# Edge counts kept on chip and turned tile by tile in attention, with six reorderings elsewhere

**Profile.** One profiled execution on the slowest core, in us unless ns is written; L12 is line 12 of the kernel. 1 busy time (PEld: TensorE's weight loads), 2 busy tenths in 40 slices (PEclk: granted clock), 3 DMA queues, 4 the chain that ended last, 5 costly groups with the idle time before them and its releaser, 6 DMA issues. The chain is left out here.

```text
span 1570.5 us, 16956 instructions
## 1 busy us (share of the span) xinstructions
PE 1349.9 (86%) x6086; PEld 1051.6 (67%) x6087; DVE 746.0 (47%) x1178; ACT 403.5 (26%) x587; POOL 86.0 (5%) x108
## 2 busy tenths in 40 slices
PE   0999945999937999939999999989888999949958
PEld 0777734877833444428888888868667888839946
DVE  5999616777551110135442222274555444443563
ACT  6212336666431101012131111131121000033320
POOL 0000002111011111010010000000000000000000
PEclk9999987999958999969999999999999999969979
DMA  4100192432248769756663333375454444273006
GB/s 173 41 28 28 63 294 70 133 126 97 104 184 338 251 250 337 279 207 212 219 250 134 119 138 139 109 283 207 161 214 168 141 139 135 89 290 140 0 14 211
DMA packets 87572, 255.73 MB, mean 163 GB/s; under 512 B 7123, under 2 KB 34259, under 8 KB 79050
## 3 DMA queue, kind: packets, MB, share of 16 engines
q1 hardware_dynamic: 74346, 206.16, 37.4%
q0 software_dynamic: 10560, 39.85, 6.9%
q10 hardware_dynamic: 2592, 8.72, 1.5%
HBM read 174.61 MB, written 80.09 MB: 162 GB/s over the span
## 5 line engine op out<-in xcount | busy, mean ns | idle before, releaser
L131 PE MATMUL sage_ps_acc<-w_sage,sage_feat_t 128*128 128x512 f32 x1920 | 451.0, 394 | 5.0 <-DVE w_sage L1499 3.3
L131 PEld LDWEIGHTS sage_ps_acc<-w_sage,sage_feat_t 128*128 128x128 f32 x1920 | 362.2, 190 | 81.3 <-DVE w_sage L1499 5.0
L1783 PE MATMUL sage_ps_acc<-neighbours,sage_counts 128*128 128x512 f32 x800 | 187.1, 392 | 4.9 <-DVE neighbours L1525 2.7
L1783 PEld LDWEIGHTS sage_ps_acc<-neighbours,sage_counts 128*128 128x128 f32 x800 | 151.4, 190 | 37.3 <-DVE neighbours L1525 3.1
L131 PE MATMUL attend_ps_h<-hidden_split,attend_weights 128*128 128x512 f32 x600 | 148.1, 407 | 0.0
L554 PE MATMUL hidden_ps_h<-w_gnn,hidden_normed_t 128*128 128x512 f32 x480 | 136.8, 415 | 0.0
L131 PEld LDWEIGHTS attend_ps_h<-hidden_split,attend_weights 128*128 128x128 f32 x600 | 116.0, 195 | 28.0
L1209 PE MATMUL expert_ps_y<-expert_w_t,expert_hidden_t 128*128 x192 | 86.7, 605 | 8.6 <-issue 8.6
L554 PEld LDWEIGHTS hidden_ps_h<-w_gnn,hidden_normed_t 128*128 128x128 f32 x480 | 84.1, 191 | 13.1
L2174 PE MATMUL ffn_ps_ring<-ffn_q_t,ffn_w_gu 128*128 128x418 f32 (+1 forms) x432 | 87.9, 360 | 1.5 <-DVE ffn_q_t L1972 1.5
L1192 PE MATMUL expert_ps_hidden<-expert_w_t,expert_rows_t 128*128 x192 | 85.9, 601 | 2.4 <-DMA expert_w_t<-in_L_ffn_W 2.4
(11 more groups left out here) (280 smaller groups left out, 1556.8 us busy)
## 6 DMA issues: line engine op xcount, KB each, us to landing
expert_w_t<-in_L_ffn_W SPq DMA_DIRECT2D x16, 2048.0 KB, 12.8
sage_feat_t<-nodes_t_dram SPq DMA_DIRECT2D x30, 1024.0 KB, 5.6
sage_counts_raw<-turned_dram SPq DMA_DIRECT2D x20, 640.0 KB, 4.7
sage_four<-x_dram SPq DMA_DIRECT2D x20, 512.0 KB, 3.6
x_dram<-sage_four SPq DMA_DIRECT2D x20, 512.0 KB, 5.7
nodes_t_dram<-sage_feat_t SPq DMA_DIRECT2D x10, 1024.0 KB, 4.9
nodes_t_dram<-sage_pair SPq DMA_DIRECT2D x10, 1024.0 KB, 5.7
ffn_x<-x_dram SPq DMA_DIRECT2D x20, 512.0 KB, 4.5
```

What stands on the lines that cost most here:

```text
L131: last = pe.matmul(out[:, a:b], left(l, k), right(r, k)[:, a:b], start=start and n == 0, stop=stop and n == 2)
L1783: last = pe.matmul(ps_acc[:, q % 3, a:a + HALF], left[:, j, :], nodes[:, j, r, a:a + HALF], start=start, stop=stop)
```

**Old kernel.**

| what | value |
|---|---|
| time, median of 3 runs | 1573.0 us (1570.63 to 1574.85) |
| the profiled execution's own time; its span | 1572.11 us; 1570.5 us |
| TensorE matmuls (PE) busy | 1349.9 us, 86% |
| VectorE (DVE) busy | 746.0 us, 47% |
| ScalarE (ACT) busy | 403.5 us, 26% |
| GpSimd (POOL) busy | 86.0 us, 5% |
| DMA moved | 255.73 MB |

**Reference program.**

```python
x = x + gat(layernorm(x), W, a, src, dst)            # graph attention
x = x + moe(layernorm(x), ...)                       # 8 experts, top 1
x = x + sage(layernorm(x), src, dst, ...)            # two SAGE layers, mean of neighbours
x = x + quantised_ffn(layernorm(x), ...)             # 4-bit weights, 16-bit activations

def gat(x, W, a, src, dst):
    h = x @ W
    e = exp(-leaky_relu((h @ a_l)[src] + (h @ a_r)[dst], 0.1))
    rowsum = segment_sum(e, src)
    return elu(segment_sum(e[:, None] * h[dst], src) / (rowsum[:, None] + 1e-5))
```

**Change tried.** The counts stay in SBUF until attention ends. Attention turns them itself: the two first tiles as a whole through the PSUM banks of the products, and the others in three groups between the parts of the products, through one bank that the spread sides use too (`ps_side`). The turned form that the SAGE layers need is stored during attention. The degrees come from sums on GpSimd and ten small matmuls. The hidden layer is cut into 9 parts a tile instead of 10.

Six other orders change: the stages of attention on each engine (row sums, the splitting of h, the scores); in the expert phase, the first loads and the splitting of the next phase's weights; in the SAGE phase, the turns of the first layer amid the products, the low parts ahead of the quantising, the weights split in fewer pieces before the last tile, and some loads; in the feed-forward phase, the input tiles in eight places instead of three.

```diff
 def graph_hidden_phase(...):
-    PARTS = 10
+    PARTS = 9
...
-            sp.wait_ge(s_added, U)
-            for t in range(T):
-                sp.wait_ge(s_flipped, GROUPS * t + GROUPS)
-                sp.dma_start(g.counts_dram[t], blocks[t % 2]).then_inc(s_counts_out[t % 2], 16)
-                sp.dma_start(g.turned_dram[t]..., graph.counts[:, :, t * P:(t + 1) * P]).then_inc(s_turned_out, 16)
-            sp.wait_ge(s_turned_out, 16 * T)
...
-                    for f in flips_at(t, i):
-                        flip(f)
...
 def attention_phase(...):
+        ps_side = ps("ps_side", [P, HALF])
+        ps_left = ps_side[:, 0:P]
+        ps_whole = ps_h[:].rearrange("p a d -> p (a d)")[:, 0:T * P]
...
-                sp.dma_start(counts[:, p], g.counts_dram.rearrange("j p n -> p j n")[:, :, ds(t * P, P)]).then_inc(s_counts[p], 16)
...
+            def store_turned(t, p, m):
+                if isinstance(t, int) and t == 0:
+                    for j in range(T):
+                        sp.dma_start(g.turned_dram[j]..., counts[:, :, j * P:(j + 1) * P]).then_inc(s_turned_out, 16)
...
-            pipeline(dve, T, [(diagonal, 0), (invert, 4), (low, 2), (finish, 4), (pad, 2), (leak, 1), (h_lows_first, 1), (h_lows_rest, 2), (route, 5)])
+            pipeline(dve, T, [(diagonal, 0), (invert, 4), (score, 6), (sum_up, 2), (finish, 4), (at_first(h_lows, 1, 2), 2), (at_first(h_lows, 7, T), 3),
+                              (low, 2), (at_first(h_lows, 2, 5), 2), (sum_up_first, 3), (route, 6), (pad, 2), (at_first(h_lows, 0, 1), 1), (leak, 1),
+                              (at_first(h_lows, 5, 7), 2)])
...
+            for t in range(1, T):          # GpSimd, after the last weigh
+                pool.tensor_tensor(counts[:, 0, 0:T * P], counts[:, 0, 0:T * P], counts[:, t, 0:T * P], ALU.add).then_inc(s_summed, 1)
...
+                    act.activation(many[:, p, a:b, :].rearrange("p j c -> p (j c)"), ps_side[:, 0:(b - a) * P], ACT.Copy).then_inc(s_flipped, 1)
...
-            pipeline(act, T, [(elu_parts, 4), (high, 2), (h_highs_rest, 2), (add_sides, 1), (h_highs_first, 1), (root, 4), (exponent, 1), (h_highs_some, 1),
-                              (exps_of, 5), (take_turned, 4)])
+            pipeline(act, T, [(at_first(h_highs, 7, T), 3), (elu_parts, 4), (take_flip(0), 1), (exps_of, 6), (take_turned, 5),
+                              (at_first(take_whole, 1), 2), (at_first(h_highs, 1, 2), 2), (high, 2), (at_first(h_highs, 2, 5), 2), (take_flip(1), 1), (root, 4), (take_flip(2), 1),
+                              (at_first(h_highs, 0, 1), 1), (add_sides, 1), (at_first(take_whole, 0), 1), (at_first(h_highs, 5, 7), 2), (exponent, 1)])
...
+                    pe.wait_ge(s_sums, t + 1)
+                    if group:
+                        pe.wait_ge(s_flipped, GROUPS * t + group)
+                    for j in range(a, b):
+                        block = counts[:, t, j * P:(j + 1) * P]
+                        last = pe.transpose(ps_side[:, (j - a) * P:(j - a + 1) * P], block, g.ident[:])
+                    last.then_inc(s_flip, 1)
...
-            pipeline(pe, T, [(attend, 3), (gate, 5), (turn, 4), (left, 0)])
+            spread(0, 0)
+            flip_whole(0)
+            flip_whole(1)
+            spread(1, 1)
+            pipeline(pe, T, [(attend(0), 3), (flip(0), 1), (attend(1), 3), (flip(1), 1), (attend(2), 3), (flip(2), 1), (attend(3), 3), (left, 1), (attend(4), 3),
+                             (row_sum, 3), (degrees, 4), (turn, 4), (gate, 5)], unrolled=True)
...
 def expert_phase(...):
             sp.dma_start(w1_t[:, 0], ...).then_inc(s_w1[0], 16)
-            for k in range(4):
-                load_w_next(k)
             sp.dma_start(w2_t[:, 0], ...).then_inc(s_w2[0], 16)
             load(1, 1, 0)
+            for k in range(4):
+                load_w_next(k)
+            load(2, 0, 1)
+            load(3, 1, 1)
             for k in range(4, K):
                 load_w_next(k)
...
-            pipeline(act, S, [(take_turned, 0), (w_highs_rest, 1), (take_hidden_t, 2), (store, 3)], pairs)
+            pipeline(act, S, [(take_turned, 0), (take_hidden_t, 2), (store, 3), (w_highs_some, 3), (w_highs_rest, 5)], pairs)
...
 def sage_phase(...):
             for t in range(1, T):
+                if t >= 2:
+                    low(2 * T + t - 2, w_turned)
                 if t < WT:
                     quantise(t)
                 if t == T - 1:
-                    w_lows(3, 0, 6)
+                    w_lows(3, 0, 3)
                 keep(1, t)
-                low(2 * T + t - 1, w_turned)
...
-            for s in range(T + 1):
-                if s < T:
-                    turn_feat(s)
-                if s:
-                    multiply(0, s - 1, s - 1, q_near(0, s - 1))
+            turn_feat(0)
+            for t in range(T - 1):
+                multiply(0, t, t, q_near(0, t), lambda: turn_feat(t + 1))
+            multiply(0, T - 1, T - 1, q_near(0, T - 1))
...
 def feed_forward_phase(...):
+    PLACES = 8
+        places = [x3[:, c, :] for c in range(SLOTS)] + [up_flat[:, c * D:(c + 1) * D] for c in range(3)] + [sig_flat[:, c * D:(c + 1) * D] for c in range(2)]
...
-            load_x3(0)
-            load_x3(1)
+            for t in range(4):
+                load_x3(t)
             load_w(0)
-            load_x3(2)
-            for c in range(1, KI):
-                load_w(c)
+            load_x3(4)
+            load_x3(5)
+            load_w(1)
+            load_x3(6)
+            load_x3(7)
```

More of the change, by code:

```diff
@@ L557, in multiply @@
                         ins.then_inc(s_h, 1)
[L559 to L567, removed]
             turn(0, 0)
@@ L577, in _, with attention_phase @@
                         turn(t + 1, i - 4)
-                    for f in flips_at(t, i):
-                        flip(f)
-def attention_phase(nc, g, x, w_gate, b_gate, h, nodes):
+def attention_phase(nc, g, counts, x, w_gate, b_gate, h, nodes):
     T, K, D, X, N = g.T, g.K, g.D, g.X, g.N
@@ L589, in attention_phase @@
         order = sb("order", [P, X])
-        counts = sb("counts", [P, 2, T, P])
+        many = sb("many", [P, 2, T, P])
         diag = sb("diag", [P, 2, P])
-        sums = sb("sums", [P, T, P])
         leaky = sb("leaky", [P, 2, T, P])
@@ L617, in attention_phase @@
         ps_turn = ps("ps_turn", [P, D])
-        ps_left = ps("ps_left", [P, P])
+        ps_side = ps("ps_side", [P, HALF])
+        ps_left = ps_side[:, 0:P]
+        ps_whole = ps_h[:].rearrange("p a d -> p (a d)")[:, 0:T * P]
         ps_small = ps("ps_small", [P, HALF])
         ps_rowsum, ps_logits = ps_small[:, 0:1], ps_small[:, X:2 * X]
+        FLIPS = [(j, min(j + 4, T)) for j in range(0, T, 4)]
+        GROUPS = len(FLIPS)
+        assert GROUPS == 3 and T == 10
         s_h_high = sem("s_h_high")
@@ L699, in pad, with row_sums, sum_up, sum_up_first @@
                     dve.memset(x_t[:, p, :], 0.0).then_inc(s_x_pad, 1)
+            def row_sums(p):
+                dve.tensor_reduce(total[:, p, :], leaky[:, p].rearrange("p j c -> p c j"), AX, ALU.add).then_inc(s_total, 1)
+            def sum_up(t, p, m):
+                if not (isinstance(t, int) and t < 2):
+                    dve.wait_ge(s_product, t + 3)
+                    row_sums(p)
+            def sum_up_first(t, p, m):
+                if isinstance(t, int) and t == 0:
+                    for first in (0, 1):
+                        dve.wait_ge(s_product, first + 3)
+                        row_sums(first)
             def low(t, p, m):
-                dve.wait_ge(s_product, t + 3)
-                dve.tensor_reduce(total[:, p, :], leaky[:, p].rearrange("p j c -> p c j"), AX, ALU.add).then_inc(s_total, 1)
                 dve.wait_ge(s_high, t + 1)
@@ L801, in add_sides, with take_flip, take, take_whole @@
                 act.wait_ge(s_leaky, t + 1)
+                if not isinstance(t, int) or t >= 2:
+                    act.wait_ge(s_weights, t - 1)
+                    act.wait_ge(s_total, t - 1)
                 for j in range(T):
-                    ins = act.activation(sums[:, j, :], ps_left[:], ACT.Identity, bias=g.sides[:, j, 1:2])
+                    ins = act.activation(leaky[:, p, j, :], ps_left, ACT.Identity, bias=g.sides[:, j, 1:2])
                 ins.then_inc(s_sums, 1)
+            def take_flip(group):
+                def take(t, p, m):
+                    if isinstance(t, int) and t < 2:
+                        return
+                    a, b = FLIPS[group]
+                    act.wait_ge(s_flip, GROUPS * t + group + 1)
+                    act.wait_ge(s_product, t + 1)
+                    act.activation(many[:, p, a:b, :].rearrange("p j c -> p (j c)"), ps_side[:, 0:(b - a) * P], ACT.Copy).then_inc(s_flipped, 1)
+                return take
+            def take_whole(t):
+                act.wait_ge(s_flip, GROUPS * t + GROUPS)
```

(98 more changed lines are left out.)

167 lines of the change are left out of this document (75 added, 92 removed).

**Forecast.** With TensorE busy for 86% of the span, only its waits or removable work counted: -15 - 6 - 6 - 9 - 4 = -40 us, 36 taken, giving 1537 us, 8 times in 10 between 1514 and 1562 us.

**Outcome.** New time over old: 0.976, so faster.

The changed kernel took 1535.41 us, the median of 4 runs (1532.22 to 1538.25), against 1573.39 us for the kernel before (now of four runs): a ratio of 0.976, 95% interval 0.9734 to 0.9786, or 38.0 us less. The profiled execution took 1538.25 us, its span is 1536.6 us.

The account below looks back on a forecast made before the run.

Parts of the forecast that it names:

- five terms: Whole kernel: attention -15, experts -6, start of SAGE -6, low parts -9, last stage -4; sum -40 us, 36 taken.
- low parts moved "ahead of the quantising": SAGE stage: of 13.5 us of waits for low parts behind the quantising, 9 us should go.
- Attention, predicted at -15 us: Hidden layer to attention: counts no longer turned, stored and read back there; about -15 us for the stage.
- the hidden layer ended 21.7 us earlier (17 predicted): Hidden layer: ends about 14 us earlier without the turning, some 17 us with the barrier's waits for stores or degrees.
- the ramp: Start of attention: 20.6 us from first diagonals to first weighted products, to lose perhaps 5 us.
- the transposes between the products: Attention: ten transposes in each of eight tiles cost 12 us, less some 5 us of waits removed.
- The expert phase, predicted at -6 us: Expert stage: first rows wait 9.2 us for a gather, the second product 8.6 us; 6 us of these counted.
- The start of the SAGE phase, predicted at -6 us: SAGE start: first two turns wait 18.6 us; the second no longer stands ahead of the first product, worth 6 us.
- The last stage, predicted at -4 us: Last stage: turns wait 8.7 us on the previous low part and more on loads; 4 us gained.
- its tail: End of the last stage: stays bound by matmuls and gains nothing.
- The feared waits on the PSUM bank: Attention: flips and spread sides share one bank; TensorE might wait about 2 us at three groups in eight tiles, 48 us.
- the strongest way to end slower: Attention: 48 us of shared-bank waits for ScalarE, kernel about 1585 us; slower by over 0.3% given 0.07.

**Why the prediction was right in its time and wrong in most of its terms.**

The forecast was 1537 us, the measurement 1535.4. The agreement of the total is largely luck: by the traces, three of five terms brought 6, 7 and 11 us less than predicted, two brought 13 and 4 us more, and the largest gain came from an edit that the prediction had not priced.

**The main cause** of the measured 38 us is one exchange in the SAGE phase, which the prediction did not name. While the second layer's products run, nine tiles of a later phase's weights are loaded, quantised on VectorE, turned on TensorE and stored. On SyncE's queue the load of tile t + 1 stood behind the store of tile t - 1; that store waits for the low part of its tile (the remainder of the split into a high and a low part), which stands behind the quantising of tile t in VectorE's program order, and the quantising waits for the load of tile t: a closed loop of about 15 us a round, against 11.8 us of TensorE's work a tile. With the load ahead of the store it waits only until its buffer has been turned. Putting this one pair of lines back cost 21 us (1554.6 us, ratio 0.9891 against 0.976), more than half of the whole gain. With some 11 us from attention, 8 from the last stage and 4 lost among the experts, all told below, the parts add up to about 36 us of the 38.

The loop shows in VectorE's waits in the kernel before, ahead of the first operation of the quantising, for the weight tiles from two of three sources (us in total, times, longest):

```profile
DVE before L1560 <- DMA sage_four<-in_L_ffn_w_down: 22.8, 3, 9.0
DVE before L1560 <- DMA sage_four<-in_L_ffn_w_up: 19.6, 3, 7.3
```

**The step that failed there:** the prediction saw 13.5 us of TensorE's waits for low parts, and took 9 us for low parts moved "ahead of the quantising". That was a misreading of the diff: the call moves from the end of one round of the loop to the start of the next, and VectorE's order stays the same. With these low parts and the split of the last weight put back as before, the kernel took 1534.4 us, no measurable difference. The waits named VectorE as the last to be done, and that was true; but in the kernel before VectorE itself stood idle for 6 to 9 us ahead of each quantising, waiting for the load. What the releaser itself waited for would have led to the queue. The size was off as well: the stretch from the last store of the first layer's output to the first mean of the second gave 22.4 us where the waits summed to 13.5, partly because a wait of 2.7 us for the last kept tile went as well, and because TensorE ran slower for a while behind a wait (a turn of eight transposes took 1.94 us instead of 1.03). In the run with the pair of lines put back the stretch was 17.8 us longer than in the changed kernel; what gave the other 4 to 5 us is open.

**Attention, predicted at -15 us, gave 8.5 in the trace, and 11 when the old hidden layer and attention were put back (1542.9 us).** Its parts were seen well: the hidden layer ended 21.7 us earlier (17 predicted), the ramp lost 7.0 us (5), and the transposes between the products cost about 0.9 us a tile, 7 in all and not 12: busy time counts each run of transposes to the recorded end of its last one, while the next product starts sooner (in the kernel before, eight transposes were recorded as 1.03 us and the product behind them started 0.79 us after the first). The cut of the hidden layer into 9 parts instead of 10 lies in the same 21.7 us, and was not tried alone. What the prediction left out was the price of the degrees: nine additions on GpSimd, 30 us back to back, to which it gave no time. While they ran, VectorE's operations with two tensors took about three to eleven times as long, the ninth tile's row sum was read late, and TensorE waited 9.0 us and came back at half clock (0.50 granted from 399.9 to 407.7 us). Without these additions the kernel took 1520.6 us, 12 us less. The trace of the kernel before showed the effect already, on one VectorE operation of attention (shortest, median and longest in ns):

```profile
L750 DVE SCALAR_TENSOR_TENSOR attend_ranked<-attend_exps,attend_exp_max,attend_order x10: 225/2136/2367, 303.9 to 451.5; 128x8 f32<-128x8 f32 x10
```

In the six of its ten executions that began while GpSimd was multiplying it took 2.1 to 2.4 us, and in the other four 0.23. The Trainium skill, page "SBUF — State Buffer", section "SBUF: two separate sides", says that VectorE and GpSimd share a pair of ports as an exclusive lock: whichever starts first holds it for its whole instruction, and on VectorE's side it is taken by an operation in a mode that uses two ports, or by one with two SBUF inputs against a GpSimd operation that reads SBUF. By that rule such a VectorE operation stands for the rest of a GpSimd operation each time, and the trace agrees: an operation on 8 elements a partition took 2.46 us instead of 0.23 while GpSimd's took 2.9 to 4.0 us each, it ended just behind one of them (395.69 us against 395.66), and statistics of one input kept their 0.69 us.

**The expert phase, predicted at -6 us, took 5.2 us more.** The two waits at its start did shrink, that for the rows from 9.2 to 6.5 us, and that of the second product from 7.8 us to none (the 8.6 us that the prediction read held 0.8 us at the end of the phase, which stayed). But the next phase's weights did not go away: they moved from ahead of the second expert matrix to ahead of the loads for the third and fifth tiles. TensorE waited 11.6 us for expert weights, in four pieces, where it had waited 2.4 us once, and sixteen matmuls took 8.6 to 10.1 us behind these waits instead of 7.0. With the old order put back the phase took 225.0 us instead of 229.2, and the kernel 1530.6 us. The prediction counted the wait that a move removes and did not ask what stands behind the moved loads.

**The start of the SAGE phase, predicted at -6 us, gave nothing.** The first product did start 6 us sooner in the trace, but the last turn of that layer did not (795.5 against 796.0 us, in a phase that began 3.3 us earlier), and loads of the next weights wait for it; TensorE then waited 3.7 us for the last kept tile and ran its next 48 matmuls in 12.8 us instead of 11.0 (granted clock 0.86). With the old order of turns the kernel took 1534.7 us, the same.

**The last stage, predicted at -4 us for input tiles in eight places instead of three, gave 7.6 in the trace.** Waits at its turns fell from 8.7 and 4.7 us to 2.0 and 3.4; its tail, from the first of the last products to the last result, stayed at 46 us, as forecast. No run tested this part alone, so its cause is argued and not shown.

**The feared waits on the PSUM bank that the turned blocks share with the spread sides,** 48 us in the strongest way to end slower, came to less than 4 us: ScalarE had taken a group nearly always before TensorE came back to the bank.

**What to carry to other kernels.**

When a wait of the busiest engine names another engine, look at what that engine waited for; in a loop over tiles, walk round the whole circle of load, work and store, written out in program order over two rounds, and see where a load in an ordered queue stands behind a store that depends on the work before. An idle engine is not a free one: before work goes to GpSimd, look at which VectorE operations, above all those with two tensors, will run beside it. And moving a transfer out of one wait places it ahead of something else, which needs to be named and priced too.

**What the runs showed that was not expected.**

- What VectorE lost beside GpSimd's additions does not show as waits: it shows as longer durations (4.21 us instead of 1.48 for 128 x 1280). One with a single tensor and 8 elements took 2.73 us instead of 0.23 as well, so two tensor inputs are not the only case.
- A wait can cost more than its length: after 9.0 us of idling in attention, sixteen small matmuls took 3.58 us instead of 1.85, and the granted clock was 0.77 of full speed over 390 to 420 us, where it was 1.00 from 270 to 390 us. But with the old hidden layer and attention put back, sixteen expert matmuls took 7.1 us behind waits of 1.4, 3.6 and 2.4 us, as at full clock (8.6 us behind one of 7.0 us). What decides is not shown.
- An earlier start of 6 us can vanish within 130 us without any sign but one wait of 3.7 us, where a later stage is paced by something that did not move.
